# Attention's end and the last projection in one stage, and first weights loaded by two queues

## The edit

`attend` of layer 2 and `project` of layer 3 become one stage, `attend_and_project`. The projection of a group runs two steps behind its attention end. The relu and the mean are added on VectorE instead of TensorE, psY has one buffer, and ScalarE instead of VectorE copies the transposes. In `convolve` SyncE issues the first indices and radial inputs ahead of the weights, and ScalarE issues the loads of M2, M3 and M4. In `contract` ScalarE issues the loads of WB and Wc1, and TensorE waits for weights ahead of its first matmul with them instead of ahead of the transposes.

```diff
--- before.py
+++ after.py
@@ -1065,21 +1065,18 @@
 
         @block.sync
         def _(sp):
+            for b in range(2):
+                sp.dma_start(idx[b][:, :], k.src_of[:, b * UC:(b + 1) * UC]).then_inc(i_sem[b], 16)
+                rbf_load(sp, b, b)
             sp.wait_ge(S["wf"], 3)
             for n in range(UC):
                 sp.dma_start(m1[n * 16:(n + 1) * 16, n // 2, n % 2 * C:(n % 2 + 1) * C], k.w["M1"]).then_inc(S["w"], 16)
-            for o in (0, 1):
-                for w, src in ((m2, k.w["M2"]), (m3, k.w["M3"])):
-                    sp.dma_start(w[o * C:(o + 1) * C, o * C:(o + 1) * C], src).then_inc(S["w"], 16)
-                sp.dma_start(m4[o * C:(o + 1) * C, :], k.w["M4"]).then_inc(S["w"], 16)
-            for b in range(2):
-                rbf_load(sp, b, b)
 
             def load(t, b, i):
                 if later(i):
                     for m in range(2):
                         sp.wait_ge(g_sem[b][m], i * 64)
-                sp.dma_start(idx[b][:, :], k.src_of[:, ds(t * UC, UC)]).then_inc(i_sem[b], 16)
+                    sp.dma_start(idx[b][:, :], k.src_of[:, ds(t * UC, UC)]).then_inc(i_sem[b], 16)
                 if later(i):
                     sp.wait_ge(S["sk"], (t - 1) * 2)
                 sp.dma_start(sh[b][:, :, :], k.sh_steps[ds(t * UC, UC), :].rearrange("t (e f) -> e t f", f=4)
@@ -1142,6 +1139,11 @@
                                                scale=sh[b][:, 4 * m + n, 0:1])
                 ins.then_inc(S["sk"], 1)
 
+            a.wait_ge(S["wf"], 3)
+            for o in (0, 1):
+                for w, src in ((m2, k.w["M2"]), (m3, k.w["M3"])):
+                    a.dma_start(w[o * C:(o + 1) * C, o * C:(o + 1) * C], src).then_inc(S["w"], 16)
+                a.dma_start(m4[o * C:(o + 1) * C, :], k.w["M4"]).then_inc(S["w"], 16)
             for t in range(2):
                 stage(0, t, t)
                 rbf_load(a, t + 2, t)
@@ -1381,9 +1383,7 @@
             for h in range(2):
                 for q in range(2):
                     sp.dma_start(wl[sides[h], q, :], k.w["W_lin1" if h or q else "W_lin0"]).then_inc(S["w"], 16)
-                    sp.dma_start(wb[sides[h], q, :], k.w[f"WB{q}"]).then_inc(S["w"], 16)
                 sp.dma_start(c0[sides[h], :], k.w["Wc0"]).then_inc(S["w"], 16)
-                sp.dma_start(c1[sides[h], :], k.w["Wc1"]).then_inc(S["w"], 16)
             for g in range(NQ):
                 reach(sp, S["o"], 2 * (g - 1))
                 n = min(8, NT - 8 * g)
@@ -1392,8 +1392,6 @@
 
         @block.tensor
         def _(pe):
-            pe.wait_ge(S["w"], 16 * 12)
-
             def turn(g, h):
                 reach(pe, S["at"], 2 * g + h)
                 for j, t in enumerate(four(g, h)):
@@ -1403,6 +1401,8 @@
                 ins.then_inc(S["tr"], 1)
 
             def maps(g, h):
+                if g == 0 and h == 0:
+                    pe.wait_ge(S["w"], 16 * 12)
                 pe.wait_ge(S["at"], 2 * g + h + 1)
                 reach(pe, S["a"], g)
                 reach(pe, S["sq"], g)
@@ -1436,6 +1436,11 @@
 
         @block.scalar
         def _(a):
+            for h in range(2):
+                for q in range(2):
+                    a.dma_start(wb[sides[h], q, :], k.w[f"WB{q}"]).then_inc(S["w"], 16)
+                a.dma_start(c1[sides[h], :], k.w["Wc1"]).then_inc(S["w"], 16)
+
             def leave(g, h):
                 a.wait_ge(S["tr"], 2 * g + h + 1)
                 reach(a, S["lin"], 2 * (g - 1) + h + 1)
@@ -2342,6 +2347,206 @@
             v.wait_ge(S["x"], NG)
 
 
+def attend_and_project(nc, k, tag, bias, gamma, beta, ptag, load_weights, outputs, att):
...
+        psY = es.enter_context(nc.psum_tensor(tag + "psY", [P, NK, 2, D], F32))
+        pj = Projection(nc, k, ptag, s, es, outputs, None, att=att, self_score=True)
...
+        def tiles_of(t):
+
+            return range((t - 2) * G, (t - 1) * G if t < NG + 1 else NT + 2) if t >= 2 else range(0)
+
+        @block.sync
+        def _(sp):
+            for n in range(2):
+                sp.dma_start(bias_row[0:1, n, :], bias.unsqueeze(0)).then_inc(S["row"], 16)
+            for dst, a in ((gamma_row, gamma), (beta_row, beta)):
+                sp.dma_start(dst[:, :], a.partition_broadcast(P)).then_inc(S["row"], 16)
+            pj.load(sp, load_weights)
+            for t in range(NG):
+                pj.store(sp, t)
+            pj.stored(sp)
+
+        @block.tensor
+        def _(pe):
+            def biased(t):
+                pe.wait_ge(S["t"], t + 1)
+                reach(pe, S["n"], t)
+                for n in range(NK):
+                    two = slice(2 * n, min(2 * n + 2, G))
+                    w = two.stop - two.start
+                    to = psY[:, n, 0:w, :].rearrange("p g d -> p (g d)")
+                    nc.tensor.matmul(to, k.ident[:, :], wide(m[:, t % 2, two, :]), start=True, stop=False)
+                    nc.tensor.matmul(to, k.ones[0:1, :], wide(bias_row[0:1, 0:w, :]), start=False, stop=True
+                                     ).then_inc(S["y"], 1)
+
+            def project_tile(n):
+                if n < NT:
+                    pj.turn(pe, n)
+                if 1 <= n <= NT:
+                    pj.multiply(pe, n - 1)
+
+            pe.wait_ge(S["row"], 64)
+            biased(0)
+            for t in range(NG + 2):
+                at = tiles_of(t)
+                if t == 2:
+                    pe.wait_ge(pj.S["w"], 16 * 4)
+                    pe.wait_ge(pj.S["fold"], 6)
+                for n in at[:3]:
+                    project_tile(n)
+                if t + 1 < NG:
+                    biased(t + 1)
+                for n in at[3:]:
+                    project_tile(n)
+
+        @block.scalar
+        def _(a):
+            def residual(t):
+                reach(a, S["t"], t - 1)
+                for g in range(G):
+                    n = t * G + g
+                    ins = nc.scalar.activation(h[:, t % 2, g, :], k.x[:, n, :], ACT.Relu, bias=k.shift[:, n:n + 1],
+                                               scale=k.rstd[:, n:n + 1])
+                ins.then_inc(S["h"], 1)
+
+            def project_tile(n):
+                if n < NT:
+                    pj.work(a, n)
+                if 1 <= n <= NT:
+                    pj.copy(a, n - 1, scalar=True)
+                if n >= 2:
+                    pj.evacuate(a, n - 2)
+
+            def normed(t):
+                a.wait_ge(S["sh"], t + 1)
+                reach(a, S["gm"], t - 1)
+                reach(a, S["x"], t - 1)
+                for g in range(G):
+                    ins = nc.scalar.activation(y[:, t % 2, g, :], psY[:, g // 2, g % 2, :], ACT.Identity,
+                                               bias=shf[:, t % 2, g:g + 1], scale=rst[:, t % 2, g:g + 1])
+                ins.then_inc(S["n"], 1)
+
+            residual(0)
+            residual(1)
+            for t in range(NG + 2):
+                at = tiles_of(t)
+                if t < NG:
+                    a.wait_ge(S["ep"], t + 1)
+                    nc.scalar.activation(std[:, t % 2, :], var[:, t % 2, :], ACT.Sqrt).then_inc(S["sq"], 1)
+                for n in at[:3]:
+                    project_tile(n)
+                if t < NG:
+                    normed(t)
+                for n in at[3:]:
+                    project_tile(n)
+                if t + 2 < NG:
+                    residual(t + 2)
+                if 1 <= t <= NG:
+                    pj.root(a, t - 1)
+
+        @block.vector
+        def _(v):
+            nc.vector.tensor_scalar(rden[:, :, :], sums[:, :, :, CH], 1e-16, None, ALU.add).then_inc(S["d"], 1)
+            v.wait_ge(S["d"], 1)
+            nc.vector.reciprocal(rden[:, :, :], rden[:, :, :]).then_inc(S["d"], 1)
+            v.wait_ge(S["d"], 2)
+
+            def mean(t):
+                reach(v, S["y"], (t - 1) * NK)
+                nc.vector.tensor_tensor(by_head(m[:, t % 2]), sums[:, group(t), :, 0:CH],
+                                        rden[:, group(t), :].unsqueeze(3).broadcast_to([P, G, H, CH]), ALU.mult
+                                        ).then_inc(S["m"], 1)
+                v.wait_ge(S["m"], t + 1)
+                v.wait_ge(S["h"], t + 1)
+                nc.vector.tensor_tensor(m[:, t % 2], m[:, t % 2], h[:, t % 2], ALU.add).then_inc(S["t"], 1)
+
+            def moments(t):
+                for g in range(G):
+                    if g % 2 == 0:
+                        v.wait_ge(S["y"], t * NK + g // 2 + 1)
+                    ins = nc.vector.bn_stats(raw[:, g, :], psY[:, g // 2, g % 2, :])
+                ins.then_inc(S["sa"], 1)
+                v.wait_ge(S["sa"], t + 1)
+                for g in range(G):
+                    ins = nc.vector.bn_aggr(mv[:, t % 2, g, :], raw[:, g, :])
+                ins.then_inc(S["ag"], 1)
+                v.wait_ge(S["ag"], t + 1)
+                nc.vector.tensor_scalar(var[:, t % 2, :], mv[:, t % 2, :, 1], EPS, None, ALU.add).then_inc(S["ep"], 1)
+
```

(88 more changed lines are left out.)

## The computation

```python
edge_index = jnp.stack([src, dst])
h = jnp.maximum(_layernorm(x, axis=-1), 0.0)
x = x + _L0_gnn_ref(h, edge_index, edge_attr_4, edge_attr_16, ...)
h = jnp.maximum(_layernorm(x, axis=-1), 0.0)
x = x + _L1_gnn_ref(h, src, dst, L1_gnn_W_src, L1_gnn_gamma, L1_gnn_beta)
h = jnp.maximum(_layernorm(x, axis=-1), 0.0)
x = x + _L2_gnn_ref(h, edge_index, edge_attr_64, L2_gnn_W, ...)
h = jnp.maximum(_layernorm(x, axis=-1), 0.0)
x = x + _L3_gnn_ref(h, edge_index, L3_gnn_W, ...)
```

```python
# layer 0
r = jax.nn.silu(edge_rbf @ M1); r = jax.nn.silu(r @ M2); r = jax.nn.silu(r @ M3)
tpw = (r @ M4).reshape(-1, 4, C)
...
A0 = msg0 @ W_lin0
...
o0 = B0 @ WB0 + sc0
# end of layer 2
h = out.reshape(n, HEADS * C) + bias
y = x + h
mu = jnp.mean(y, axis=-1, keepdims=True)
var = jnp.var(y, axis=-1, keepdims=True)
return (y - mu) * jax.lax.rsqrt(var + LN_EPS) * gamma + beta
# start of layer 3, on relu(layernorm(x))
xl = (x @ W).reshape(n, H, C)
a_src = jnp.einsum('nhc,hc->nh', xl, att_src)
a_dst = jnp.einsum('nhc,hc->nh', xl, att_dst)
```

## Where the time went without the edit

| | us |
|---|---|
| median of 3 runs | 5691.26 (5690.53 to 5697.49) |
| profiled execution | 5680.25 |
| span of its profile | 5678.4 |

### One profiled run, no edit

How to read it: one execution, slowest core, us unless ns; L and a number is a source line. 1 busy time by engine, 2 the same in 40 slices (tenths; PEclk the granted TensorE clock), 3 DMA queues, 4 the chain that set the end, 5 groups by cost and what they waited for, 6 DMA issues and landing times. The chain is left out here.

```text
span 5678.4 us, 90391 instructions
## 1 busy us (share of the span) xinstructions
PE 4124.4 (73%) x22227; PEld 3174.2 (56%) x22228; DVE 3991.9 (70%) x8362; ACT 3120.4 (55%) x8998; POOL 3416.0 (60%) x3592
## 2 busy tenths in 40 slices
PE   4799999999876666666665666666666566666666
PEld 2577777777664555555554555555543455555552
DVE  4688888888755333333346888888877788888888
ACT  3799999999735444444444444444444344444442
POOL 2466666666402777777742777777730677777760
PEclk8899999999977888888877787788888788888887
DMA  7433333333313444544433444444421444444442
GB/s 255 105 94 93 93 93 93 94 93 94 84 34 89 135 135 134 136 135 134 131 109 100 143 143 142 142 142 142 142 64 38 141 143 142 141 141 141 140 122 94
DMA packets 677753, 676.59 MB, mean 119 GB/s; under 512 B 457142, under 2 KB 546135, under 8 KB 675851
## 3 DMA queue, kind: packets, MB, share of 16 engines
q0 software_dynamic: 173552, 491.76, 29.7%
q1 hardware_dynamic: 363791, 153.85, 10.1%
q10 hardware_dynamic: 140316, 29.88, 2.5%
HBM read 616.96 MB, written 57.70 MB: 119 GB/s over the span
## 5 line engine op out<-in xcount | busy, mean ns | idle before, releaser
L869 POOL DMA_INDIRECT g1rows<-rows,g1idx x880 | 831.6, 945 | 551.2 <-DMA g1idx<-src_of 283.5
L1103 POOL DMA_INDIRECT c0rows<-rows,c0idx x880 | 860.9, 978 | 483.0 <-issue 344.5
L1852 POOL DMA_INDIRECT g3rows<-sender_rows,g3idx x880 | 837.2, 951 | 502.3 <-issue 259.8
L1852 POOL DMA_INDIRECT g2rows<-sender_rows,g2idx x880 | 839.9, 954 | 397.5 <-issue 261.4
L1132 ACT ACTIVATE c0z<-c0rows,c0sh 128x128 f32<-128x128 f32 x2640 | 792.1, 387 | 0.0
L990 DVE TENSOR_TENSOR acc<-acc,g1psA 128x258 f32 x660 | 279.8, 424 | 721.4 <-PE g1psA L895 567.7
L898 PE MATMUL g1psA<-g1rows,g1sel 128*128 128x129 f32 x2640 | 473.3, 347 | 358.6 <-DMA g1rows<-rows,g1idx 316.9
L1886 PE MATMUL g3psA<-g3rows,g3sel 128*128 128x136 f32 x2640 | 459.4, 337 | 329.9 <-DVE g3rows L2083 243.4
L1886 PE MATMUL g2psA<-g2rows,g2sel 128*128 128x132 f32 x2640 | 459.2, 338 | 325.1 <-DVE g2rows L2083 245.9
L898 PEld LDWEIGHTS g1psA<-g1rows,g1sel 128*128 128x128 f32 x2640 | 454.1, 258 | 401.8 <-issue 338.4
L1886 PEld LDWEIGHTS g3psA<-g3rows,g3sel 128*128 128x128 f32 x2640 | 418.9, 238 | 354.1 <-issue 233.5
(11 more groups left out here) (439 smaller groups left out, 8649.4 us busy)
## 6 DMA issues: line engine op xcount, KB each, us to landing
g2bc<-dst_rows SPq DMA_DIRECT2D x55, 512.0 KB
g3bc<-dst_rows SPq DMA_DIRECT2D x55, 512.0 KB, 3.9
g1f<-in_edge_attr SPq DMA_DIRECT2D x103, 256.0 KB
c0rows<-rows,c0idx POOLq DMA_INDIRECT x880, 2.8
g1rows<-rows,g1idx POOLq DMA_INDIRECT x880
g2rows<-sender_rows,g2idx POOLq DMA_INDIRECT x880
g3rows<-sender_rows,g3idx POOLq DMA_INDIRECT x880
rbf_steps<-prep_extra POOLq DMA_DIRECT2D x7, 1024.0 KB, 8.7
```

Of the source, the lines that this page charges most:

```text
L869: g.indirect_dma_start(rows[b][:, u, 0:D], None, k.table, bass.IndirectOffsetOnAxis(ap=idx[b][:, u:u + 1], axis=0)).then_inc(r_sem[b], 16)
L1103: g.indirect_dma_start(rows[b][:, m, place(n), :], None, k.table, bass.IndirectOffsetOnAxis(ap=idx[b][:, 4 * m + n:4 * m + n + 1], axis=0) ...
L1852: g.indirect_dma_start(rows[b][:, u, 0:TW], None, k.sender_rows, bass.IndirectOffsetOnAxis(ap=idx[b][:, u:u + 1], axis=0)).then_inc(gas[b] ...
```

## A guess before measuring

Where the change acts, the kernel was taken as bound by chains between engines, one pass for each stage. Terms: 5691 - 3 (join) - 7 (contraction loads) = 5681 us; range 5663 to 5704.

## Timing with the edit

New time over old: 1.0037, so close to no change.

The changed kernel takes 5715.38 us (median of 8 runs, 5709.28 to 5720.18) against 5695.5 us before (median of 8); the ratio is 1.0037 (interval 1.0026 to 1.0048), a loss of about 21 us. The forecast was 5681 us.

A forecast was written before the change was run, and what follows sets the result against it.

The forecast's parts named there:

- mean and bias at the 61 us: Joined stage: TensorE keeps about 61 us there besides 76, 137 us in all, after dropping one of three bias-stage matmuls.
- a psY block at 8.7 us: Full step of the joined stage: ScalarE waits 8.7 us while TensorE computes psY.
- the first two steps of the joined stage: Steps 0 and 1 of the joined stage: 18 us each.
- the three that also project seven tiles: Steps 2 to 4 of the joined stage: 25 us each, with projected tiles at some 1.6 us each.
- the chain of waits: Joined stage: ScalarE and TensorE alternate in fixed order with single psY; TensorE waits 3.3 us for norms, 3.5 for residuals.
- The other side: Joined stage: tiles cost 2.0 us instead of 1.6 at clock 0.85; join loses 17 us, kernel 5701; slower overall 0.18.
- A gain of 3 us: Joined stage: 196 us against 198 for the two stages, so 3 us gained with the barrier.
- The loads: Weight and index loads: 0 in the first layer and 7 us less in the contraction.
- The first layer: First layer: first TensorE work waits behind the clearing of acc, which ends at 191.0, so earlier loads gain 0.
- The contraction: Contraction: transposes start at once, ScalarE is free near 1546.4 instead of 1554.2, so 7 us less.

## Review

### Why the prediction was wrong

**The main cause.** The join made the kernel slower because TensorE ran most of its psY blocks at 1.2 GHz instead of 2.4. A psY block is its run of matmuls for one group of seven tiles, four PSUM banks. The change moved the add of the relu to VectorE and left two matmuls for each bank, one of 128 rows and one, the bias, of a single row. In that mix the clock did not rise in 14 us of unbroken work, and where a block began at 2.4 GHz it fell in the first two banks; 60.6 us of mean and bias matmuls became 96.8. With the bias contracted over 128 rows and nothing else changed, the joined stage fell from 230.0 to 181.6 us and the kernel from 5715.4 to 5663.2. With 127 of the 128 rows zero it was 5663.7, so the rows do it and not the data. Why the clock goes by them no run shows. A smaller part of the 48 us is not the clock's: in that mix 512-column matmuls also follow each other more slowly at either level, every 2.00 us instead of 1.83 and every 1.05 instead of 0.86. Over the stage's 56 matmuls that is some 8 us, an estimate from these starts.

**The step that failed.** The prediction kept mean and bias at the 61 us they had had, and a psY block at 8.7 us. Taking out a matmul was counted as work saved, and the price of those that stayed as fixed. But that price had been paid at a clock that did not come back without the removed matmul. A block took 12 to 14 us. With it the first two steps of the joined stage took 23.4 us each (forecast 18), and the three that also project seven tiles 31 to 32.5 (forecast 25); the stage came to 230 where 196 had been summed. With the bias on 128 rows the same steps measure 17.2 and 22.9 to 24.8 us and the stage 181.6. So the chain of waits had been read about rightly, some 14 us too dear over the whole, and the price of the psY block was the term that was wrong, through the clock.

**The other side.** The prediction did name a lower clock as the way to a loss, 0.85 with tiles at 2.0 us, and put it on the gaps and on the tiles: 17 us lost, 5701. The cause and most of the place were off. The clock was 0.68, and the excess lay mostly in the psY matmuls: 36 us over their time before, against 17 us (69.0 + 24.1 against 55.8 + 20.2) in the projection's. The gaps were not the cause of the loss: with the bias on 128 rows TensorE waited the same 28 us for the norms and 11 us for the first mean, at a clock of 0.85. With the relus of a later group moved ahead of four tiles it waited 10 us less for the relus of the projected tiles, at 0.66. The gaps do have a price. The first bank behind a wait of 9 us costs 2.04 and 1.92 us for its two matmuls with 128 rows as well, and the projection's matmuls still have 84.4 us there (62.8 + 21.6), 8 more than in two stages. But that part is in the kernel that won too.

The Trainium skill, "TensorE: Matmul & The Clock Gate", Part 1, says that throttled is the default state and that the gate opens according to how busy the engine has been recently. By busy time alone this trace disagrees: TensorE had no idle time in the psY block from 4264.65 us and stayed at 1.2 GHz to its end. The measurement decides: here the rows that the matmuls contract mattered as well.

**The join itself.** A gain of 3 us was forecast from overlap, with the barrier in it. The 198 us that the sum was held against run over both stages and already hold the 1.4 us between them, so 196 against 198 gives 2. No run shows the overlap alone. With the relu added on TensorE again, the joined stage has the same three matmuls for each bank as the two stages. It took 212.7 us against their 197.5 (kernel at 1.0016 against 0.9985 of the time before), while its matmuls took 183.4 us against 164.8: joined, the same work was slower by 15 us, and the 19 us that its matmuls grew are enough to account for it. With the bias on 128 rows in both, the joined kernel with two matmuls for each bank is 17 us faster than the one with two stages and three (5663.2 against 5680.6). That gain belongs to the join and to the dropped matmul together, 28 us of TensorE's time in the kernel before. Moving the relus of the later group ahead of four tiles gave 6.5 us in the stage.

**The loads.** Right. The first layer gained nothing: its first matmul stands behind the 10.5 us clearing of acc and starts at 191.18 us instead of 191.17, though the indices are now issued first and the weights by two queues. The contraction was forecast to gain 7 us; its first matmul with weights starts at 1550.1 instead of 1557.3 us. The loads alone, without the join, ran at 0.9985 of the time before, 8.5 us less.

**The sum.** -7 for the loads stands. The forecast -3 for the join is +32 in the traces: +48 from the single row of the bias (230.0 against 181.6 us) and -16 from all the rest of the new stage (181.6 against 198.0). Without the join the kernel ran at 0.9985 of the time before and with it at 1.0037, which makes the join +30 by the ratios and the whole +21.

### What to carry to other kernels

A bias added by a matmul with a single row was cheap only while other matmuls brought TensorE's clock up beside it. Before a full-width matmul beside it is taken away, ask what the mix becomes, and give the bias 128 rows (broadcast, or with zeros) where it gets to be half of the matmuls. Where it was one of three, some blocks still rose only after 9 or 15 us. When matmuls of one shape change their mean duration between two traces, look at the granted clock first and then at what the engine does in the block, not only at how long it waits. Sum such a change at both clock levels: here the level outweighed everything that the new order gained. And when a join and a dropped instruction come in one change, price them apart.

### What the hardware did that was not expected

- TensorE worked for 14 us without a pause at 1.2 GHz (2.04 to 2.08 us for a 512-column f32 matmul) while every second matmul contracted one row. With 128 rows the same block reached 1.02 us in its second bank.
- The clock also fell while TensorE was busy: in the block from 4321.06 us, in that mix, matmuls went from 1.10 to 2.07 us with no wait between them.
- Zero rows count: 127 rows of zeros gave the same clock, 0.85 (stage 181.2 us), as 128 rows of data (181.6).
- A matmul beside a single-row one starts later at either level: in the changed kernel 512-column matmuls follow each other every 2.00 us at 1.2 GHz and every 1.05 at 2.4, with 128 rows every 1.83 and 0.86.
- A third matmul in each bank cost no TensorE time: three took 97.6 us, two had taken 96.8.
- With one single-row matmul in three the clock came up, but not always soon: blocks that began at 1.2 GHz rose within 5.1 us in the kernel before, and after 9 and 15 us in two blocks of the joined stage with the relu on TensorE. Once up, they stayed up to the end of their block. With 128 rows everywhere the latest rise was after 6.4 us. In the kernel with two stages 128 rows moved them only from 197.5 to 196.2 us. What decides between an early and a late rise, and what lies between one in three and one in two, was not tried.
